# Causal scores on 32x64 array tiles, wide probability-value products, and engine loops written out in a decoder layer

**Profile.** One profiled execution on the slowest core, in us unless ns is written; L12 is line 12 of the kernel. 1 busy time (PEld: TensorE's weight loads), 2 busy tenths in 40 slices (PEclk: granted clock), 3 DMA queues, 4 the chain that ended last, 5 costly groups with the idle time before them and its releaser, 6 DMA issues. The chain is left out here.

```text
span 725.6 us, 21386 instructions
## 1 busy us (share of the span) xinstructions
PE 662.5 (91%) x6498; PEld 576.3 (79%) x6498; DVE 574.6 (79%) x2432; ACT 523.3 (72%) x1871; POOL 461.7 (64%) x825
## 2 busy tenths in 40 slices
PE   3899999999999999999999999999852999999970
PEld 1689999999999999999999999999641776777750
DVE  0489999999999999999999999999851466665650
ACT  1599999999999999999999999999510434333320
POOL 1355567777777777777777776776652166666663
PEclk9999999999999999999999999999955999999995
DMA  6010101111101101101101101101006545445210
GB/s 188 19 31 28 31 27 35 43 32 34 42 29 33 40 29 34 39 29 36 37 29 36 37 29 36 37 26 59 13 19 204 148 142 154 146 134 164 74 41 11
DMA packets 44497, 42.76 MB, mean 59 GB/s; under 512 B 8014, under 2 KB 36085, under 8 KB 44322
## 3 DMA queue, kind: packets, MB, share of 16 engines
q1 hardware_dynamic: 39968, 33.65, 16.2%
q0 software_dynamic: 4480, 8.53, 3.5%
q10 hardware_dynamic: 2, 0.00, 0.0%
HBM read 31.74 MB, written 11.20 MB: 59 GB/s over the span
## 5 line engine op out<-in xcount | busy, mean ns | idle before, releaser
L687 ACT ACTIVATE gl<-ps,wr 128x512 f32<-128x512 f32 x76 | 52.1, 687 | 85.4 <-PE ps L552 84.5
L1025 POOL DMA_INDIRECT routed_rows<-x,ipos x64 | 67.7, 1058 | 55.9 <-POOL x L1022 54.8
L1063 POOL DMA_INDIRECT out<-on,ids x76 | 75.0, 987 | 23.2 <-issue 21.7
L552 PE MATMUL ps<-xrT,wr 128*128 128x512 f32 x152 | 71.0, 611 | 0.9 <-DVE xrT L954 0.9
L558 PE MATMUL ps<-wr,gl 128*128 128x128 f32 x608 | 71.3, 275 | 0.1
L558 PEld LDWEIGHTS ps<-wr,gl 128*128 128x128 f32 x608 | 69.5, 192 | 0.8 <-issue 0.5
L639 ACT ACTIVATE pr<-ps,nmx 128x64 f32<-128x64 f32 x256 | 61.2, 348 | 1.4 <-DVE nmx L768 1.4
L657 ACT ACTIVATE pr<-ps,nmx 128x64 f32<-128x64 f32 x256 | 59.8, 324 | 0.0
L1047 POOL TENSOR_TENSOR rstd<-ve,cst 128x1 f32<-128x1 f32 x64 | 36.9, 577 | 27.7 <-DVE ve L864 27.6
L999 POOL TENSOR_TENSOR qkp<-rc,rs 64x160 f32<-64x160 f32 x64 | 33.1, 517 | 33.6 <-DVE rs L736 33.6
L552 PEld LDWEIGHTS ps<-xrT,wr 128*128 128x128 f32 x152 | 28.4, 197 | 30.1 <-issue 30.1
(11 more groups left out here) (174 smaller groups left out, 2413.7 us busy)
## 6 DMA issues: line engine op xcount, KB each, us to landing
wr<-wpack SPq DMA_DIRECT2D x19, 514.5 KB
xr<-routed_rows SPq DMA_DIRECT2D x19, 264.0 KB, 2.8
xT<-xT_in SPq DMA_DIRECT2D x64, 64.0 KB, 1.9
x_in<-x SPq DMA_DIRECT2D x64, 64.0 KB, 1.8
cT<-cT_in SPq DMA_DIRECT2D x64, 64.0 KB
routed_rows<-padrows SPq DMA_DIRECT2D x7, 264.0 KB, 2.5
b2b<-b_rows SPq DMA_DIRECT2D x19, 64.0 KB
out<-on,ids POOLq DMA_INDIRECT x76
```

The source lines that it names most:

```text
L552: mm(hid[fc][:], hw_[:, fc * P:(fc + 1) * P], xrT[(k - 1) % 2][:], start=True, stop=True).then_inc(S.h_ps, 1)
L687: nc.scalar.activation(gl[(k - 1) % 2][:, fc, :], hid[fc][:], ACT.Gelu, bias=wr[(k - 1) % 4][:, FF + FC * E + fc:FF + FC * E + fc + 1]).th ...
L1025: Q.indirect_dma_start(xs, bass.IndirectOffsetOnAxis(ipos[s // 4 % 2][:, (s % 4):(s % 4) + 1], 0), x2[s % 8][:], None, bounds_check=DUMMY ...
L1063: Q.indirect_dma_start(out, bass.IndirectOffsetOnAxis(ids[kb % 4][:, q:q + 1], 0), on[kb % 4][:, q, :], None, bounds_check=TOKENS - 1, oob ...
```

**Timings so far.**

| | before |
|---|---|
| time, median of 3 | 726.48 us |
| the profiled execution's own time | 727.4 us |
| its span | 725.6 us |
| TensorE matmul busy | 662.5 us (91%), 6498 instructions |
| VectorE busy | 574.6 us (79%), 2432 instructions |
| ScalarE busy | 523.3 us (72%), 1871 instructions |
| GpSimd busy | 461.7 us (64%), 825 instructions |
| first / last start of a tile's QKV product (L402) | 18.1 / 495.1 us |

**Reference program.**

```python
def attn(x):                       # 16 heads of 8, 4 key/value heads
    q = rope((x @ Wqa @ Wqb).reshape(b, s, 16, 8))
    k, v = kv parts of (x @ Wkva @ Wkvb), k = rope(k), each repeated for 4 query heads
    scores = einsum('bqhd,bkhd->bhqk', q, k) * scale, -inf above the diagonal
    return einsum('bhqk,bkhd->bqhd', softmax(scores), v) @ Wout + bout
def xattn(q, c):                   # 16 heads; key allowed if i == j or min(i, j) % 32 == 0
    ...
def ffn(x):                        # all experts' gelu(x @ W1 + b1) @ W2 + b2, the one of the argmax gate kept
    ...
x = layernorm(x + attn(x))
x = layernorm(x + xattn(x, ctx))
x = layernorm(x + ffn(x))
```

**Patch.** Queries are transposed without padding (one transpose), keys are copied four times side by side (`kr`) and transposed once; GpSimd spreads the keys into `kx`, 512 columns with zeros off the own head group. The causal mask is put into four PSUM banks with bfloat16 products (identity by mask), and eight score products accumulate on it, each on 32 rows by 64 columns of the array. The maxima and subtractions of the scores are split by bank. The probability-value products take both halves of heads in one product of 128 columns, eight instead of sixteen. The order of operations on every engine, their lags (up to 14 steps), and the use of the banks are other ones. All loops are written out.

```diff
-SKEW = 12
-LEAD = 16
-RESIDUAL_LAG = 1
-CONTEXT_LAG = 1
+SKEW = 14
+RESIDUAL_LAG = 0
+CONTEXT_LAG = 3
...
         def steps(eng, step):
-            for t in range(LEAD):
+            for t in range(TILES + SKEW):
                 step(t, t % UNROLL, t // UNROLL)
-            with eng.Fori(LEAD // UNROLL, TILES // UNROLL) as i:
-                for k in range(UNROLL):
-                    step(i * UNROLL + k, k, i)
-            for t in range(TILES, TILES + SKEW):
-                step(t, t % UNROLL, t // UNROLL)
...
         def block_steps(eng, step, skew):
-            for j in range(B_LEAD):
-                step(j, j % UB, j // UB)
-            with eng.Fori(B_LEAD // UB, B_END // UB) as i:
-                for k in range(UB):
-                    step(i * UB + k, k, i)
-            for j in range(B_END, BLOCKS + skew):
+            for j in range(BLOCKS + skew):
                 step(j, j % UB, j // UB)
...
 # TensorE: masks and scores
-                    mm(ps0[:, 0:256], qT_s[s % 2][:, 256:384], kfm[s % 2][:], start=True, stop=True)
-                    mm(ps0[:, 256:512], qT_s[s % 2][:, 384:512], kfm[s % 2][:], start=True, stop=True).then_inc(S.s1, 1)
...
-                    mm(ps1[:, 0:256], qT_s[s % 2][:, 0:128], kfm[s % 2][:], start=True, stop=True)
-                    mm(ps1[:, 256:512], qT_s[s % 2][:, 128:256], kfm[s % 2][:], start=True, stop=True).then_inc(S.s0, 1)
...
+                    mm(ps6[:, 0:G * SEQ], ident16[:], mask16[:], start=True, stop=False).then_inc(S.mk2, 1)
...
+                    mm(ps0[:, 0:G * SEQ], ident16[:], mask16[:], start=True, stop=False).then_inc(S.mk1, 1)
...
+                    mm(ps2[:, 0:G * SEQ], ident16[:], mask16[:], start=True, stop=False).then_inc(S.mk3, 1)
...
+                    mm(ps5[:, 0:G * SEQ], ident16[:], mask16[:], start=True, stop=False).then_inc(S.mk0, 1)
...
+                    for bb in range(2):
+                        for r, bank in enumerate([ps5, ps0, ps6, ps2]):
+                            m = mm(bank[SEQ * bb:SEQ * (bb + 1), 0:G * SEQ], qTk[s % 2][SLOT * r:SLOT * (r + 1), SEQ * bb:SEQ * (bb + 1)],
+                                   kx[s % 2][SLOT * r:SLOT * (r + 1), G * SEQ * bb:G * SEQ * (bb + 1)], start=False, stop=True)
+                    m.then_inc(S.scores, 1)
...
 # TensorE: transposes of queries and keys
-                    tr(ps4[:, 0:P], qkp[s % 2][:, R * P:(R + 1) * P], K.ident).then_inc(S.kT, 1)
...
-                    for r in range(R):
-                        m = tr(ps7[:, r * P:(r + 1) * P], qkp[s % 2][:, r * P:(r + 1) * P], K.ident)
+                    tr(ps3[:, 0:P], qk[s % 2][:, 0:P], K.ident)
+                    tr(ps3[:, P:2 * P], kr[s % 4][:], K.ident).then_inc(S.qT, 1)
...
 # TensorE: probability-value products
-                    for half, pt in enumerate([pT0[s % 2], pT1[s % 2]]):
-                        for bb in range(2):
-                            for r2 in range(2):
-                                for gp in range(2):
-                                    z = 2 * r2 + gp
-                                    m = mm(ps6[SLOT * z:SLOT * (z + 1), (2 * half + bb) * SEQ:(2 * half + bb + 1) * SEQ],
-                                           vb[s % 4][:, SLOT * (2 * bb + gp):SLOT * (2 * bb + gp + 1)],
-                                           pt[:].rearrange("p (r g b q) -> p r g b q", r=R // 2, g=2, b=2)[:, r2, gp, bb], start=True, stop=True)
+                    for bb in range(2):
+                        for r2 in range(2):
+                            for gp in range(2):
+                                z = 2 * r2 + gp
+                                m = mm(ps3[SLOT * z:SLOT * (z + 1), 0:2 * P].rearrange("p (y b q) -> p y b q", y=2, b=2)[:, :, bb],
+                                       vb[s % 8][:, SLOT * (2 * bb + gp):SLOT * (2 * bb + gp + 1)],
+                                       pT[s % 2][:].rearrange("p (y r g b q) -> p y r g b q", y=2, r=R // 2, g=2, b=2)[:, :, r2, gp, bb], start=True, stop=True)
...
 # ScalarE: the keys four times, and a copy of half the size
+                    cp(kr[s % 4][:].rearrange("p (r z) -> p r z", r=R), qk[s % 2][:, P:QKW].unsqueeze(1).broadcast_to([P, R, G * DH])).then_inc(S.kr, 1)
...
-                    cp(qT_s[s % 2][:], ps7[:]).then_inc(S.qTc, 1)
+                    cp(qTk[s % 2][:], ps3[:, 0:2 * P]).then_inc(S.qTc, 1)
...
 # VectorE: one reduction less, maxima and subtractions by bank
-                    V.tensor_reduce(kf[s % 4][:], ps4[:, 0:P].rearrange("p (b k) -> p k b", b=2), AX.X, ALU.add).then_inc(S.kf, 1)
...
-                    V.tensor_reduce(nmx1[s % 4][:], ps0[:].rearrange("p (h k) -> p h k", k=SEQ), AX.X, ALU.max, negate=True).then_inc(S.max1, 1)
...
+                    V.tensor_reduce(nmx2[s % 4][:], ps6[:, 0:G * SEQ].rearrange("p (h k) -> p h k", k=SEQ), AX.X, ALU.max, negate=True).then_inc(S.max2, 1)
...
 # GpSimd: the keys spread, in place of two padded sums and a half-size spread
+                    tt(kx[s % 2][:].rearrange("p (b g k) -> p b g k", b=2, g=G), qTk[s % 2][:, P:2 * P].rearrange("p (b k) -> p b k", b=2).unsqueeze(2).broadcast_to([P, 2, G, SEQ]),
+                       K.gmask.unsqueeze(1).unsqueeze(3).broadcast_to([P, 2, G, SEQ]), ALU.mult).then_inc(S.kx, 1)
```

More of the change, by code:

```diff
@@ L89, in constants @@
     put("sin", np.concatenate([np.tile(-sin[:, None, :], (1, m, 1)), np.tile(sin[:, None, :], (1, m, 1))], 1).reshape(P, QKW))
-    g, s = p // SLOT, p % SLOT
-    put("gmask", ((g[:, None] == np.arange(G)) | (s[:, None] >= 16)).astype(np.float32))
+    put("gmask", (p[:, None] // DH % G == np.arange(G)).astype(np.float32))
     b, i, h = np.meshgrid(np.arange(2), np.arange(2), np.arange(H), indexing="ij")
@@ L117, in constants @@
     put("half", np.full((P, UNROLL), -0.5))
[L119 to L123, removed]
+    put("causal", np.where(np.arange(SEQ)[None, :] > pos[:, None], NEG, 0.0))
     v = np.zeros((P, 2, 2, 2, 16), np.float32)
@@ L308, in _ @@
             sp.dma_start(b2_c[:], wpack[:, :, WCOLS - FC - 1:WCOLS].rearrange("e p c -> p e c")).then_inc(bcol_loaded, 16)
-            qlo, qhi = _C["qkpad"]
             vlo, vhi = _C["vpad"]
-            for i in range(2):
-                sp.dma_start(qkp[i][:], consts[:, qlo:qhi]).then_inc(pads_loaded, 16)
-            for i in range(4):
+            for i in range(8):
                 sp.dma_start(vb[i][:], consts[:, vlo:vhi]).then_inc(pads_loaded, 16)
@@ L393, in _ @@
             pe.wait_ge(cst_loaded, 16)
-            pe.wait_ge(S.setup_v, 10)
-            pe.wait_ge(pads_loaded, 160)
+            pe.wait_ge(S.setup_v, 12)
+            pe.wait_ge(pads_loaded, 192)
             def step(t, k, i):
+                u, s = t - 8, k - 8
+                if live(u):
+                    after(pe, S.w5, u)
+                    tr(ps4[:, 0:P], w5[s % 2][:, H:H + P], K.ident)
+                    tr(ps4[:, P:2 * P], pd[s % 2][:], K.ident).then_inc(S.PT, 1)
+                u, s = t - 4, k - 4
+                if live(u):
+                    after_last(pe, (S.exp3, u + 2), (S.attn, u - 1), (S.exp3, u + 1), (S.attn, u - 2))
+                    after(pe, S.oc, u)
+                    for rp in range(R // 2):
+                        m = tr(ps2[:, rp * P:(rp + 1) * P], o_s[s % 2][:, rp * P:(rp + 1) * P], K.ident)
+                    m.then_inc(S.oT, 1)
                 u, s = t, k
@@ L403, in step @@
+                u, s = t - 10, k - 10
+                if live(u):
+                    after(pe, S.x2Tc, u)
+                    mm(ps6[:, 0:EXPERTS], x2T[s % 4][:], W.Wg, start=True, stop=True).then_inc(S.gate, 1)
                 u, s = t - 6, k - 6
                 if live(u):
[L405 to L413, removed]
+                    after_last(pe, (S.sub0, u + 4), (S.q2c, u - 1), (S.sub0, u + 3), (S.q2c, u - 2))
+                    mm(ps5[:, 0:P], W.Wq, x1T[s % 4][:], start=True, stop=True).then_inc(S.q2, 1)
@@ L414, in step @@
                 u, s = t - 3, k - 3
                 if live(u):
-                    after(pe, S.attn, u)
-                    tr(ps6[:, 0:P], att[s % 4][:], K.ident).then_inc(S.attT, 1)
+                    after_last(pe, (S.qTc, u + 2), (S.oc, u - 1), (S.pTc0, u - 1), (S.qTc, u + 1), (S.oc, u - 2), (S.pTc0, u - 2))
+                    for q in range(4):
+                        m = tr(ps3[:, q * P:(q + 1) * P], pr0[s % 2][:, q * P:(q + 1) * P], K.ident)
+                    m.then_inc(S.pT0, 1)
@@ new lines, in step @@
+                u, s = t - 8, k - 8
+                if live(u):
+                    after(pe, S.PTc, u)
+                    mm(ps4[:, 0:E], PT[s % 2][:, P:2 * P], V[s % 4][:], start=True, stop=True).then_inc(S.od, 1)
+                u, s = t - 3, k - 3
+                if live(u):
+                    after_last(pe, (S.vc, u - 3), (S.x1p, u - 2), (S.attTc, u - 2), (S.pTc1, u - 1), (S.vc, u - 4), (S.x1p, u - 3))
+                    for q in range(4):
```

(181 more changed lines are left out.)

466 lines of the change are left out of this document (172 added, 294 removed).

**Forecast.** TensorE was taken to set the first stage's pace at 7.72 us a tile; a period of 7.15 saves 0.57 us on 64 tiles, 36 us, two more skew steps give back about 4, hence 694 us, range 674 to 720.

**Outcome.** Change in run time: -2.8%.

| | before | after |
|---|---|---|
| time, median | 726.59 us (4 runs) | 706.16 us (4 runs, 705.73 to 706.46) |
| ratio | | 0.972 (0.9708 to 0.9731) |
| span of the profiled execution | 725.6 us | 704.4 us |
| first to last start of a tile's QKV product | 477.0 us | 444.7 us |
| last QKV product to the first expert product | 63.4 us | 75.5 us |

A forecast was written before the change was run, and what follows sets the result against it.

The forecast's parts named there:

- Array tiles overlap: First-stage scores on TensorE: eight score products on array tiles run together, about 0.6 us against 3.52 in series.
- The feared slower case: Scores: array tiles on different rows do not overlap; scores 1.9 us, TensorE 8.0 a tile, 748 us; chance of slower 0.10.
- Masks: First stage, TensorE: four added bfloat16 mask products of 256 columns, about 0.12 us each, add 0.48 us per tile.
- the probability-value products: First stage, TensorE: eight wide products stay near 0.58 us per tile.
- TensorE's list of 6.7 us: First stage, per tile: 7.72 - 1.76 - 0.33 + 0.48 + 0.6 = 6.7 us of TensorE work.
- The period of 7.15 us: First stage: a tile takes 7.15 us as three nearly full engines wait on each other, saving 36 us on 64 tiles.
- The skew: First-stage pipeline: two more steps of skew give back about 4 us.
- Writing the loops out brings nothing: Loops: writing them out should bring nothing, since the loops already run with TensorE never idle.

**Why the prediction was right, and where it was not.**

The forecast was 694 us with a range of 674 to 720; the kernel took 706.16 us, from 726.59. The direction and TensorE's part in it were forecast rightly. The time lies 12 us above the forecast, about 4 us by the tile and 8 by the skew, and it lies in the range by luck in one respect: the forecast took the writing out of the loops for worthless, and without it nearly nothing is gained. The main cause of the gain: TensorE alone set the pace before, 100.00 of 100 us busy at 7.76 us a tile, and the change took so much from its list that VectorE (97.81) and ScalarE (97.71) now hold the tile at 7.24 us. That is worth 32.3 us in the first stage, and two more steps of skew give 12.1 us back. It was to be had only with the loops written out: the new body in hardware loops took 725.0 us.

- **Array tiles overlap: right.** The forecast gave the eight score products 0.6 us in place of 1.76; the trace shows 0.62. With all eight on the same 32 rows the group took 2.79 us at the same clock. The feared slower case, in which rows do not overlap, did not come. Masks were put at 0.48 us and took 0.44; the probability-value products at 0.58 and took 0.57, so making them wide gained nothing.
- **TensorE's list of 6.7 us: too small.** With VectorE and ScalarE relieved, TensorE ran full at 7.00 us a tile. The sum left out the slots that grow around the score group: 0.20 us from the last mask to the first score pass where another mask takes 0.11, and 0.27 us for the transpose behind the scores where another takes 0.11. These two make 0.25 us of the missing 0.3.
- **The period of 7.15 us: nearly right.** It is 7.24 on average; it lies at 7.09 before the routing work joins and every fourth tile takes 7.51. The forecast also started from 7.72 us a tile before, where every fourth tile took 7.88 and the average was 7.76. The stage gained 32.3 us where 36 was forecast. That the other two engines hold it was borne out: without the mask products TensorE had 0.44 us less to do and the time stayed (708.1 us); with two maxima fewer and wider exponentials, which wait for no maximum, it fell to 685.4 us.
- **The skew: mis-sized, the larger miss.** "Two more steps of skew give back about 4" put a drain step at 2 us, without a reason. A drain step takes 6.2 us in both traces (43.5 us for seven, 55.5 for nine), and the whole drain grew from 63.4 to 75.5 us. The trace of the kernel before already has the 43.5 us. A drain step is not nearly empty: TensorE was busy 39.5 of 63.6 us of the drain before and 48.1 of 75.4 after, at a granted clock of 0.72 and 0.76. No run changed the skew alone, so that the 12.1 us are the two steps is read from the traces.
- **Writing the loops out brings nothing: wrong for this body.** It is true of the kernel before (726.83 us with its loops written out), and that is where the argument stood. It did not ask whether the new body still runs well in a loop. With the hardware loops put back the changed kernel took 725.0 us. VectorE then stood 1.84 to 2.17 us at each of five turns while instruction blocks were fetched; with VectorE's list alone written out the kernel took 711.6 us, so 13.4 of the 18.8 us are VectorE's. It does not go by what the body does: the old body made longer by 24 small instructions a turn stood 2.0 to 2.3 us at each turn and took 736.9 us, and the new body made 16 shorter did not stand at a turn. Bodies of 311 and 313 recorded instructions a turn were replayed, bodies of 329 and 336 were fetched.

The Trainium skill, page "Runtime: NRT & Kernel Launch", section "Instruction fetch mechanics", says that an engine holds 512 instructions (2048 for TensorE), fetched in sequence, and that a taken branch whose target is not among them must wait for a DMA. The traces agree in kind: the stands appear together with fetches at the loop's turns. The number 512 alone does not tell when a body is replayed: one of 329 recorded instructions was fetched at every turn. With VectorE's list written out one block of 8 KB came for every 128 recorded instructions, so hardly any are missing from the records.

What stays open is, first, whether the length of the looped body decides or the number of these blocks that it touches, which also depends on where it begins. By the traces the two fetched bodies reach into a fourth block of 128 instructions and the two replayed ones do not, and no run moved a body without changing its length. Open are also the other 5.4 us between loops on four engines and none, which show as a VectorE multiplication of 1.20 instead of 0.47 us on every fourth tile beside an unbroken run of GpSimd work, and how the 7.24 us divide between VectorE and ScalarE.

**What to carry to other kernels.**

When the fullest engine is relieved, the next ones set the new pace: take the gain as the distance to them, not as what was removed. A change that makes a looped body longer can lose its gain at the loop's turns, so look for instruction fetches inside the loop and a stand of type "issue" at its head, and compare with the lists written out. An added lag in a software pipeline can cost most of a step in the drain, here about 6 us against 7.24 in the steady stage; read it from the drain before and not from the work that is left.

**What the runs showed of the hardware.**

- Eight float32 passes on tiles of 32 rows by 64 columns start within 0.05 us of each other, the second eight 0.27 us behind the first. All sixteen occupy TensorE 0.62 us, where two full-array passes of 256 columns take 0.44. Put on the same rows they start 0.22 us apart, 2.79 us for sixteen.
- A VectorE body of 313 recorded instructions was replayed without one fetched block; bodies of 329 and 336 were fetched at every turn, at 1.8 to 2.3 us a turn; whether by length or by place was not separated. A block of 8 KB holds 128 VectorE instructions (1025 recorded from the first to the ninth of nine blocks). Straight lists are fetched too (23 blocks on one instruction queue and 21 on the other between 200 and 440 us in the changed kernel), and neither TensorE, VectorE nor ScalarE stood 0.3 us in that time.
- With the scores on one row group TensorE was busy 100.00 of 100 us and was granted 0.88 of the clock; in the changed kernel, busy 99.42, it was granted 1.00. In a stretch granted 0.50 (408 to 410 us), 1.2 GHz, transposes took 0.21 instead of 0.11 us; ahead of it, from 400.05 to 402.84 us, TensorE had done sixteen passes on 32 rows of the array at the full clock. A full TensorE does not by itself keep the full clock. The windows line of that kernel:

```profile
220.00:320.00 100.00, 100.00 (x809) 83.60 (x808) 73.51 (x347) 74.95 (x289) 55.53 (x99) 0.88 0.10 28
```
